# Mamba mixer with int4 FFN on one core: x and B put by token through DRAM and VectorE's 32x32 transposition instead of TensorE

### What is the reference?

```python
proj = jnp.einsum('bld,pd->blp', hidden_states, in_proj_w)
gate, hbc, dt = proj[..., :I], proj[..., I:I + CONV_DIM], proj[..., -H:]
conv = conv_bias
for k in range(K):
    conv = conv + pad[:, k:k + L, :] * conv_weight[:, k]
xBC = jax.nn.silu(conv)                      # x (I wide), B and C (G*N wide)
dt_p = jax.nn.softplus(dt + dt_bias)
dA, dtx = jnp.exp(dt_p * -jnp.exp(A_log)), dt_p[..., None] * x
def step(state, inp):
    dA_t, dtx_t, B_t, C_t = inp
    state = state * dA_t[..., None, None] + dtx_t[..., None] * B_t[:, :, None, :]
    return (state, jnp.einsum('bhpn,bhn->bhp', state, C_t))
y = ys + x * D
yn = y * rsqrt(mean(y * y over a group) + EPS) * norm_weight * silu(gate)
out = jnp.einsum('bli,di->bld', yn, out_proj_w)
```

### Which lines change?

The tiles of the next unit are projected in another order: the four x tiles and a gate tile, then B, then C. Each finished x and B tile is stored to DRAM as it is (features by tokens), and for each step SyncE reads it back in blocks: a partition of `land` holds runs of 32 values (128 bytes), so that four DMAs of 32 partitions bring 128x128 per tile with the 32x32 blocks in exchanged places. VectorE's 32x32 transposition of the whole of `land` then gives x by token in `xdt`, which it multiplies by dt in place, and B in `btok`. The five products with the identity on TensorE go. The table of dt moves to the PSUM bank that held the transposed x, the mask's product to the bank of B_YD, the tanh of the convolution tiles to the bank of their projection, and the product with ecum stays in the bank of B_YO. `wo_raw` shrinks to two slices, whose loads and splits are reordered. ScalarE's copy to z_hi comes ahead of the weight splits.

```diff
-DT, WE, CUM, DEC = range(4)
...
-TILES = [(True, 0), (True, 1), (True, 2), (False, 0), (True, 3), (True, 4), (True, 5), (False, 1), (False, 2), (False, 3)]
+WE, CUM, DEC = range(3)
...
+TILES = [(True, 2), (True, 3), (True, 4), (False, 0), (True, 5), (True, 0), (True, 1), (False, 1), (False, 2), (False, 3)]
 BANKS = [0, 1, 2, 0, 1, 2, 0, 1, 2, 1]
...
 SLOTS = [([0], [1]), ([2, 3], [4]), ([5], [6, 7]), ([8], [9])]
+BY_TOKEN = [0, 1, 2, 4, 5]
+NBT = len(BY_TOKEN)
+EARLY = CT
 SPLIT_AT = [1, 1, 2, 2, 3, 3, 5, 5, 6, 6]
-WO_AT = [2, 2, 6, 6]
...
+    xs_dram = nc.dram_tensor("xs_dram", [NU * NBT, P, L], F32, kind="Internal").ap()
+    xs_blocks = xs_dram.rearrange("(u k) (i b) (c j a) -> u c j b k i a", k=NBT, i=4, c=NC, j=4)
...
-        wo_raw = sb("wo_raw", [P, CT, DM], F32, mix)
+        wo_raw = sb("wo_raw", [P, 2, DM], F32, mix)
...
-        smask = sb("smask", [P, Q], F32, mix)
+        land = sb("land", [P, NBT, Q], F32, mix)
...
-        B_OP, B_XT, B_S, B_YD, B_YO = bank[3:8]
+        B_OP, B_DT, B_S, B_YD, B_YO = bank[3:8]
+        dt_tab = B_DT.rearrange("p (u c h) -> p u c h", u=NU, c=NC)
+        smask = B_YD[:, 0:Q]
...
+        def tanh_in_sbuf(n, u):
+
+            return not TILES[n][0] or (u == 0 and n < 3)
+
+        def tanh_of(n, u):
+            return th[:] if tanh_in_sbuf(n, u) else bank[BANKS[n]][:]
+
         def wait_tile_read(eng, n, u):
 
-            if TILES[n][0]:
+            if TILES[n][0] and tanh_in_sbuf(n, u):
                 wait(eng, taps, u * NCONV + tiles_up_to(n + 1, True))
             else:
                 wait(eng, xc_done, u * NTILE + n + 1)
...
-            def load_wo(g):
-                wait(sp, wo_lo_done, g * CT)
-                sp.dma_start(wo_raw[:], wo[g]).then_inc(s_woraw, 16)
+            def load_wo(g, pieces):
+                for k in pieces:
+                    first = isinstance(g, int) and g == 0
+                    wait(sp, wo_lo_done, 0 if first else g * CT + k - 1)
+                    if first and k > 1:
+                        sp.wait_ge(w_lo_done, k + 3)
+                    sp.dma_start(wo_piece(g, k), wo[g, :, k, :]).then_inc(s_woraw[k if first else k % 2], 16)
...
+            def store_x(u, b, k):
+
+                n = BY_TOKEN[k]
+                sp.wait_ge(xc_done, u * NTILE + n + 1)
+                sp.dma_start(xs_dram[u * NBT + k], xc[:, b, TILES[n][1], :]).then_inc(s_xs[k], 16)
+
+            def load_x_blocks(u, c, q, part):
+
+                ks = range(NBT) if c > 0 else range(EARLY) if part == 0 else range(EARLY, NBT)
+                for k in ks:
+                    sp.wait_ge(s_xs[k], (u + 1) * 16)
+                wait(sp, bt_done, q)
+                for j in range(4):
+                    sp.dma_start(land[j * 32:(j + 1) * 32, ks[0]:ks[-1] + 1, :].rearrange("p k i -> p (k i)").rearrange(
+                        "p (k i a) -> p k i a", i=4, a=32), xs_blocks[u, c, j, :, ks[0]:ks[-1] + 1]).then_inc(s_land[part], 16)
...
+            for k in range(1, EARLY):
+                store_x(0, 0, k)
+            load_x_blocks(0, 0, 0, 0)
+            store_x(0, 0, EARLY)
+            load_x_blocks(0, 0, 0, 1)
+            load_x_blocks(0, 1, 1, 0)
 
             def body(g):
                 for b, c, u, q, more, gn, bn in steps(g):
+                    if more and c == 1:
+                        store_x(u + 1, bn, 0)
+                    if more and c == 2:
+                        store_x(u + 1, bn, 1)
+                        store_x(u + 1, bn, 2)
                     if c < NC - 2:
                         load_cum(g, b, c + 2, u, q + 2)
                         load_ecum(g, b, c + 2, u)
+                        load_x_blocks(u, c + 2, q + 2, 0)
                     elif more:
                         load_cum(gn, bn, c + 2 - NC, u + 1, q + 2)
-                        load_ecum(gn, bn, c + 2 - NC, u + 1)
+                        if c == 2:
+                            store_x(u + 1, bn, 3)
+                            load_x_blocks(u + 1, 0, q + 2, 0)
+                            store_x(u + 1, bn, EARLY)
+                        else:
+                            load_x_blocks(u + 1, 0, q + 1, 1)
+                            load_ecum(gn, bn, c + 2 - NC, u + 1)
+                            load_x_blocks(u + 1, 1, q + 2, 0)
                     st = b * NC + c
                     if not last_group(g):
                         for n in range(NTILE):
                             if SPLIT_AT[n] == st + 1:
                                 load_w(g + 1, n)
-                        if st == 0:
-                            load_wo(g + 1)
+                        if st in (0, 3):
+                            load_wo(g + 1, (0, 1) if st == 0 else (2, 3))
                     elif st in (1, 2):
...
-                pe.wait_ge(bt_done, min(q + 2, NU * NC))
+                pe.wait_ge(sm_done, min(q + 2, NU * NC))
...
-                nc.tensor.matmul(B_S[:, 0:Q], xc[:, b, 0, s], xc[:, b, 1, s], start=True, stop=True)
...
-                nc.tensor.transpose(B_S[:, Q:2 * Q], xc[:, b, 0, s], ident).then_inc(st_done, 1)
-                wait(pe, xdt_done, q)
-                for k in range(CT):
-                    last = nc.tensor.transpose(B_XT[:, k * P:(k + 1) * P], xc[:, b, 2 + k, s], ident)
-                last.then_inc(xt_done, 1)
+                nc.tensor.matmul(B_S[:, 0:Q], xc[:, b, 0, s], xc[:, b, 1, s], start=True, stop=True).then_inc(st_done, 1)
...
-                        wait(pe, t1_done, nd - 1)
+                        wait(pe, y_done, nd - 1)
...
-                    wait(act, xc_done, u * NTILE + n)
-                    nc.scalar.activation(th[:], acc[:, TILES[n][1] % 2, :], ACT.Tanh, scale=0.5).then_inc(th_done, 1)
+                    if tanh_in_sbuf(n, u):
+                        wait(act, xc_done, u * NTILE + n)
+                    nc.scalar.activation(tanh_of(n, u), acc[:, TILES[n][1] % 2, :], ACT.Tanh, scale=0.5).then_inc(th_done, 1)
...
-                    slot(SLOTS[c][0] if more else [], bn, u + 1)
+                    slot(SLOTS[c][0][:1] if more else [], bn, u + 1)
+                    if last_group(g):
+                        for t in tiles_in_part(3, [b * NC + c - 1]):
+                            copy_x2(t)
+                    act.wait_ge(z_done, q + 1)
+                    wait(act, op_done, q)
+                    nc.scalar.activation(z_hi[:], zbuf[:], ACT.Copy).then_inc(z_hi_done, 1)
+                    slot(SLOTS[c][0][1:] if more else [], bn, u + 1)
...
-                    if last_group(g):
-                        for t in tiles_in_part(3, [b * NC + c - 1]):
-                            copy_x2(t)
-                    act.wait_ge(z_done, q + 1)
-                    wait(act, op_done, q)
-                    nc.scalar.activation(z_hi[:], zbuf[:], ACT.Copy).then_inc(z_hi_done, 1)
                     slot(SLOTS[c][1] if more else [], bn, u + 1)
...
-                nc.gpsimd.tensor_tensor(wo_lo[:, g % 2, k, :], wo_raw[:, k, :],
+                nc.gpsimd.tensor_tensor(wo_lo[:, g % 2, k, :], wo_piece(g, k),
...
-                    nc.vector.scalar_tensor_tensor(out=xc[:, b, k, :], in0=th[:], scalar=1.0, in1=acc[:, k % 2, :],
+                    nc.vector.scalar_tensor_tensor(out=xc[:, b, k, :], in0=tanh_of(n, u), scalar=1.0, in1=acc[:, k % 2, :],
                                                    op0=ALU.add, op1=ALU.mult).then_inc(xc_done, 1)
...
+            dve.wait_ge(pre_pe, 5)
+            dve.wait_ge(pre_act, 6)
+            for b in range(NB):
+                last = nc.vector.tensor_scalar(dt_tab[:, b::NB, :, :].rearrange("p g c h -> p c g h"),
+                                               by_token(bank[3][:], b), 0.5, None, ALU.mult)
             last.then_inc(pre_dve, 1)
...
-            def matrix(b, c, u, q):
+            def operands(b, c, u, q):
 
                 nd = u * (NC - 1) + c
-                dve.wait_ge(st_done, q + 1)
-                wait(dve, dh_done, nd)
-                nc.vector.tensor_tensor(smask[:], B_S[:, 0:Q], mask4, ALU.mult).then_inc(sm_done, 1)
-                nc.vector.tensor_copy(btok[:], B_S[:, Q:2 * Q]).then_inc(bt_done, 1)
-                dve.wait_ge(xt_done, q + 1)
+                dve.wait_ge(s_land[0], (q + 1) * 64)
                 wait(dve, yd_done, q)
                 wait(dve, xw_done, nd)
-                nc.vector.tensor_tensor(xdt[:], B_XT[:].rearrange("p (h d) -> p h d", h=HG),
-                                        tab[:, u, DT, c, :].unsqueeze(2).broadcast_to([P, HG, HD]), ALU.mult
+                nc.vector.transpose(xdt[:].rearrange("p h d -> p (h d)"), land[:, 0:CT, :].rearrange("p k i -> p (k i)")
+                                    ).then_inc(xt_done, 1)
+                dve.wait_ge(xt_done, q + 1)
+                nc.vector.tensor_tensor(xdt[:], xdt[:], dt_tab[:, u, c, :].unsqueeze(2).broadcast_to([P, HG, HD]), ALU.mult
                                         ).then_inc(xdt_done, 1)
+                dve.wait_ge(s_land[1], (u + 1) * 64)
```

(66 more changed lines are left out.)

### What did one profiled run look like?

One profiled execution on the slowest core, in us unless ns is written; L12 is line 12 of the kernel. 1 busy time (PEld: TensorE's weight loads), 2 busy tenths in 40 slices (PEclk: granted clock), 3 DMA queues, 4 the chain that ended last, 5 costly groups with the idle time before them and its releaser, 6 DMA issues.

```text
span 1074.4 us, 17525 instructions
## 1 busy us (share of the span) xinstructions
PE 1028.0 (96%) x5576; PEld 839.2 (78%) x5576; DVE 895.5 (83%) x1328; ACT 674.6 (63%) x1269; POOL 809.1 (75%) x681
## 2 busy tenths in 40 slices
PE   5899999999999999999999999999999888999994
PEld 4678888888888888888888888888888666777883
DVE  6878788888887888888888888887979998888887
ACT  3756766657575657565756666576754545778753
POOL 5268877787778868786878687869675785899996
PEclk9999999999999999999999999999999888999998
DMA  6132424332433333323332442333222330222222
GB/s 245 60 118 65 107 60 134 80 89 61 127 88 80 69 119 89 79 79 112 108 79 76 123 104 69 104 84 98 70 65 83 93 93 12 73 78 67 71 59 79
DMA packets 114074, 95.36 MB, mean 89 GB/s; under 512 B 5312, under 2 KB 95552, under 8 KB 112960
## 3 DMA queue, kind: packets, MB, share of 16 engines
q1 hardware_dynamic: 113984, 94.24, 31.6%
HBM read 91.60 MB, written 2.62 MB: 88 GB/s over the span
## 4 chain that ended last, share of the span: by engine, by line
PE 81%; DVE 9%; POOL 5%; issue 2%; ACT 1%; DMA 0%; SPq 0%; DVEq 0%; POOLq 0%; ACTq 0%
PE pair L504 18%; PE pair L506 18%; PE pair L505 18%; PE pair L620 6%; PE pair L695 5%; PE pair L696 5%; PE pair L628 4%; PE pair L637 4%; POOL xin L1168 3%; PE pair L604 2%; DVE acc L1222 2%; PE pair L600 1%; DVE ln_st L1189 1%; POOL d_acc L1168 1%; PE pair L575 1%
## 5 line engine op out<-in xcount | busy, mean ns | idle before, releaser
L504 PE MATMUL pair<-xT_hi,w_hi 128*128 128x512 f32 x640 | 256.4, 401 | 2.0 <-DVE gate L1233 2.0
L1222 DVE SCALAR_TENSOR_TENSOR acc<-pair,par,acc 128x511 f32<-128x511 f32 (+2 forms) x288 | 214.9, 746 | 44.7 <-ACT acc L795 37.9
L506 PE MATMUL pair<-xT_hi,w_lo 128*128 128x512 f32 x640 | 250.8, 392 | 0.0
L505 PE MATMUL pair<-xT_lo,w_hi 128*128 128x512 f32 x640 | 249.6, 390 | 0.0
L828 ACT ACTIVATE cumb<-cumb,tab 128x128 f32<-128x128 f32 x512 | 156.1, 391 | 0.0
L1086 POOL TENSOR_TENSOR zbuf<-ybuf,gate 128x512 f32<-128x512 f32 x64 | 84.0, 1312 | 90.2 <-DVE ybuf L1381 90.2
L506 PEld LDWEIGHTS pair<-xT_hi,w_lo 128*128 128x128 f32 x640 | 120.4, 188 | 26.5
L504 PEld LDWEIGHTS pair<-xT_hi,w_hi 128*128 128x128 f32 x640 | 120.7, 189 | 25.7 <-issue 2.8
L505 PEld LDWEIGHTS pair<-xT_lo,w_hi 128*128 128x128 f32 x640 | 120.9, 189 | 23.6
L1100 POOL TENSOR_TENSOR z_lo<-zbuf,z_hi 128x512 fp32r<-128x512 f32 x64 | 82.7, 1292 | 64.2 <-ACT z_hi L904 64.2
L806 ACT ACTIVATE th<-acc 128x512 f32<-128x512 f32 x96 | 59.9, 624 | 109.8 <-DVE acc L1222 108.1
(11 more groups left out here) (154 smaller groups left out, 2306.9 us busy)
## 6 DMA issues: line engine op xcount, KB each, us to landing
cumb<-cum_dram SPq DMA_DIRECT2D x64, 512.0 KB, 5.5
w_raw<-in_win SPq DMA_DIRECT2D x72, 256.0 KB, 3.0
ecum<-ecum_dram SPq DMA_DIRECT2D x96, 128.0 KB, 3.5
wo_raw<-in_wo SPq DMA_DIRECT2D x8, 1024.0 KB, 9.3
f_q<-in_gu_q SPq DMA_DIRECT2D x14, 512.0 KB, 3.5
f_q<-in_dn_q SPq DMA_DIRECT2D x14, 256.0 KB, 2.6
oacc<-in_x SPq DMA_DIRECT2D x8, 256.0 KB, 5.4
xin<-in_x SPq DMA_DIRECT2D x8, 256.0 KB, 4.1
```

The costliest lines, as they stand in the source:

```text
L504: nc.tensor.matmul(o, l_hi, r_hi, start=first, stop=False)
L505: nc.tensor.matmul(o, l_hi, r_lo, start=False, stop=False)
L506: return nc.tensor.matmul(o, l_lo, r_hi, start=False, stop=final)
L1222: last = nc.vector.scalar_tensor_tensor(out=acc[:, k % 2, d:L], in0=bank[BANKS[n]][:, 0:L - d], scalar=par[:, u // NB, p0 + TAPS - 1 - d:p ...
```

### What were the times without the change?

| | before |
|---|---|
| time, median of three runs | 1074.99 us |
| profiled execution: its own time, and its span | 1076.16 us, 1074.4 us |
| TensorE (PE) busy, of the span | 1028.0 us, 96% |
| VectorE (DVE) busy | 895.5 us, 83% |
| GpSimd (POOL) busy | 809.1 us, 75% |
| ScalarE (ACT) busy | 674.6 us, 63% |
| share of the chain that ended last: PE, DVE, POOL | 81%, 9%, 5% |
| time of the 16 DMA engines taken by the queue's packets | 31.6% |
| from 155 to 700 us (545.0 us): PE, DVE, POOL, ACT busy | 545.0, 452.5, 422.0, 348.4 us |
| the same stretch: granted clock of TensorE, DMA share | 1.00, 0.35 |

### What happened to the run time?

Change in run time: +4.5%.

| | before | after |
|---|---|---|
| time, median of four runs | 1075.3 us (1074.06 to 1076.40) | 1123.11 us (1122.39 to 1123.89) |
| ratio, with its 95% interval | 1 | 1.0447 (1.0434 to 1.0459) |
| span of the profiled execution | 1074.4 us | 1120.3 us |
| 155 to 700 us: TensorE busy, granted clock | 545.0 us, 1.00 | 511.9 us, 0.97 |

What follows compares the result with a forecast made beforehand. The prediction took TensorE to bound the kernel, busy for all 545.0 us between 155 and 700 us. From 1075 it took 35 us for the removed transpositions and added 8 for round trips: 1048 us, range 1035 to 1090.

Steps and rivals of the forecast that it cites:

- if nothing else takes over: Condition on TensorE's saving: 0.55 us in each of 64 steps gives 35 us if no other engine becomes the bound.
- The term for TensorE: Each of 64 steps loses five transpositions by matrix product, 0.55 us on TensorE's own chain, 35 us less in all.
- VectorE's term: Transpositions add about 0.7 us per step, 44 us; masked sums over 93 tiles give back about 36; load stays below TensorE's.
- The rival that was named: 128-byte pieces queue, reload takes some 14 us, VectorE then TensorE wait over 1 us per step: about 1110 us; slower 0.30.
- 30 to 45 had been assumed: Time in ns per new DMA packet, adding 5 to 7 us to a 12 us step; engines near 70 to 90%.
- the first unit's round trip and B's short way: First unit's trip through DRAM and B's store-to-use path at each unit's end: 6 to 9 us not all hidden; 8 summed.

### Why was the prediction wrong?

The forecast was 1048 us (1035 to 1090), a gain on 1075; the time is 1123.11 us. The direction is wrong, by one term that the sum did not have.

**The main cause.** The change moves the scaling and splitting of the output weights on ScalarE from the third to the second step of each unit, ahead of the first pass of the unit's fifth projection tile. There its 2.6 us delay VectorE's taps of that tile and, behind them in VectorE's list, the state update; TensorE's output projection, which writes the bank that the state update reads, then waits 3.2 us and runs the next 2.7 us at a granted clock of 0.50. The third interval, from the third step's first product to the fourth's, grows from 14.84 to 19.36 us on average over 14 units, 63 us in all. With that one move put back, the time falls from 1123.11 to 1070.03 us, and that third interval to 15.21. Put alone into the kernel before, the same one-line move takes it from 1075 to 1137 us. Left in the second step but behind the fifth tile on ScalarE's list, it costs nothing: 1070.37 us.

**The step that failed: "if nothing else takes over".** The prediction read TensorE as the bound because it was busy for 545.0 of 545.0 us, and charged the change only with what it takes from TensorE. A full engine shows that no wait ends late; it doesn't show how nearly one does. The timeline before had the answer: in the unit read, the state was ready 0.58 us before the output projection began. By that count, taking 0.56 us per step off TensorE leaves next to no slack, even with every other list untouched, and the change also moved 2.6 us on ScalarE ahead of that state update. The reordering of the splits was part of the change, and the sum put it at nothing without a reason; it cost 53 us.

**What held.** The term for TensorE: each interval that nothing disturbs is shorter by 0.54 to 0.56 us (14.78 to 14.22, 11.17 to 10.61, 11.25 to 10.71 in most units), as forecast from the 0.55 us between two weight loads. VectorE's term: the 128x512 transposition takes 703 ns, forecast 0.7 us, and the masked sum with tanh in PSUM 689 ns, forecast 684; VectorE's busy time is 893.3 us, for 895.5. The Trainium skill says in "VectorE: DVE Perf Modes", section "The three transpose paths", that VectorE's transposition works within 32x32 blocks only. That is why the blocks have to be put in their places by the loads; the trace shows the operation's price and not the rule.

**The rival that was named was the wrong one.** The prediction's way to a slower time was the DMA: 128-byte pieces at today's 47.6 ns per packet, a reload of some 14 us, about 1110 us. The time came out near that by chance, for another reason. The packets' time on the 16 DMA engines rose from 31.6% to 47.3% of the span, from 5432 to 8478 us, which is 16.6 ns for each of the 183,938 packets more, where 30 to 45 had been assumed; a block load of 80 KB, four of which make a reload, landed in 2.7 us. The same traffic runs in the kernel with the splits put back, which is faster than the one before. Of the 8 us that the sum allowed for the first unit's round trip and B's short way, the start took 4.0: the first step's products begin that much later, with 2.46 and 2.21 us of VectorE's waits for the blocks ahead of them.

**Why 1070 and not 1048 us.** With the splits put back, TensorE no longer bounds the kernel alone: of the chain of work that ended last it holds 47%, VectorE 20% and ScalarE 13%, where before it held 81%. What is lost against 0.56 us won in every step: The third interval is 15.21 us where 14.28 would be the full gain, 13 us over 14 units; in it TensorE waits up to 0.9 us for the state, at full clock. The fourth is 11.24 where 10.69 would be, 8 us over 14 units; there TensorE waits for VectorE's masked matrix. The start costs 3.6 us and the first interval about 2, nearly all in the first unit. The last two units win 1.1 us where 3.9 were counted. Together that is some 29 us, of which the forecast allowed 8. With the projection weights' splits out of ScalarE's way too, the third interval fell to 14.83 us, so part of its rest is the same queue and part VectorE's own list. But the time rose to 1074.04 us, since VectorE now waited 22.2 us for B's blocks.

The traces show two parts of this wait, in medians over 10 to 13 units. Counted from SyncE's store of a unit's fourth x tile, VectorE comes to B's transposition after 13.3 us with the splits alone put back, and 1.3 us sooner, after 12.0, both with the projection weights' splits moved too and with both of ScalarE's moves undone (1089.21 us). And SyncE issues B's blocks later, after 8.1 and 8.5 us for 7.2, since B's store stands behind the loads of x's blocks, and these wait for the fourth tile's store to land: 3.6 and 4.0 us for 2.2. In these two kernels that store follows the 512 KB load of cumb by 4.5 and 4.1 us and not by 5.8; that the load, which takes 6.2 to 6.6 us to land, holds the store up is not shown by a run.

### What carries over to other kernels?

An engine that is busy all the time says which engine to relieve, not how much of the relief will arrive: read from the timeline how long before its use each operand of that engine was ready, step by step, for that slack is what the relief consumes first. In a diff, price every move within an engine's list, not only what is added or removed: 2.6 us of work that has no deadline, put ahead of an operation that has one, cost more than the whole gain. And cut two traces at the same recurring instruction: four mean intervals gave here at once which step lost the time and that the other three behaved as planned.

### What did the runs show of the hardware?

- In this kernel idle times of TensorE of 2.6 and 3.2 us cost more than their length. After 3.2 us of waiting the granted clock was 0.50 for the next 2.7 us, products starting every 0.43 us instead of 0.23; after a wait of 0.65 us, with the splits put back, it stayed at 1.00. In the old kernel with the early splits, which idled 2.60 us, the slow stretch (0.50 from 436.7 to 440.0 us) began only some 1.3 us after the products had resumed. The Trainium skill describes two levels, 1.2 and 2.4 GHz, in "TensorE: Matmul & The Clock Gate", section "Part 1: The HAM clock gate"; the trace's 0.50 and 1.00 agree with them.
- GpSimd became faster though its work is the same: busy 725.7 us for 809.1. Its sum over 128x128 went from 872 to 464 ns on average, that over 128x256 from 1070 to 738, in the stretch of 155 to 700 us. What changed beside it is that three of VectorE's operations, the masked sum, the mask product and the sum into ybuf, have one input in PSUM where they had two in SBUF; the first two went from 1071 to 689 and from 1529 to 1222 ns, the third hardly, from 693 to 688. The Trainium skill states in "SBUF — State Buffer", section "SBUF: two separate sides", that a VectorE operation with two SBUF inputs and a GpSimd operation that reads SBUF block each other; these numbers agree, and no run undid that part alone. On that reading some 380 of the masked sum's 1071 ns before were such a conflict, which is argued and not shown; in its favour, three masked sums after the change that still have both inputs in SBUF, at the start, took 681 to 694 ns.
